# Sparse attention between two expert layers: queries rotated and turned earlier in a tile, one-hot tables made for two chunks at once

### What does this kernel compute?

```python
def _attn(x, ...):                     # x: (2, 1024, 128), after a layer norm
    c_kv = x @ W_dkv                                    # 32 wide
    q_i = (x @ idx_wq).reshape(B_, L_, 4, 64)
    k_i = x @ idx_wk
    I = einsum('bths,h->bts', relu(einsum('bthd,bsd->bths', q_i, k_i)), idx_w)
    local = (kpos >= qpos - 64 + 1) & (kpos <= qpos)
    I = where(local, inf, I); I = where(kpos > qpos, -inf, I)
    _, idx = top_k(I, 96)                               # 64 local keys and 32 far ones
    key_c, value = (c_kv @ W_uk)[bi, idx], (c_kv @ W_uv)[bi, idx]   # gathered by query
    query_c = (c_q @ W_uq); query_r = _pope(c_q @ W_qr, angles_q)   # c_q = x @ W_dq
    key_r = _pope((x @ W_kr)[bi, idx], angles_k)        # rotated by rank
    scores = (q_c . k_c + q_r . key_r) * scale          # 8 heads
    out = softmax(scores) . value
    return out @ W_out

def reference(x, ...):
    x = x + 0.5 * _ffn(_layernorm(x))
    x = x + _attn(_layernorm(x))
    return x + 0.5 * _ffn(_layernorm(x))
```

### What was edited?

On GpSimd the two halves of a tile's query rotation go from steps 1 and 2, after the division and the keys, to steps 0 and 1, ahead of the division. The turning of the rotated queries into QT stays in step 4 but stands ahead of the next queries' products and the index scores, on TensorE and on ScalarE. The one-hot comparisons take 2048 indices for one block of 128 keys instead of 1024: half 0 (chunks 0 and 1) is made in steps 2 and 3, half 1 (chunks 2 and 3) in step 4 for key blocks 0 to 3 and in step 0 of the next tile for key blocks 4 to 7. The broadcast loads of the indices are two for a tile instead of four. For tile 0 VectorE adds the gathered low parts two steps earlier. The folding of the weights on TensorE goes from before the first token transposes to before the key products.

```diff
@@ plan()
+def hot_halves(n):
+    return (0, 1) if place(n)[1] else (1,)
...
+    h_tasks = [(n, half) for n in range(NT) for half in hot_halves(n)]
...
+            if p == 4 and 0 <= n < NT:
+                a_tasks += [("QT", n, h) for h in range(2)]
             if p == 3 and 1 <= nn < NT:
                 a_tasks.append(("cq", nn))
...
             if p == 4 and 2 <= m < NT:
                 a_tasks += [("score", m, s, h) for s in range(len(halves(m))) for h in range(IDX_HEADS)]
-            if p == 4 and 0 <= n < NT:
-                a_tasks += [("QT", n, h) for h in range(2)]
@@ sync
-                    for p in chunks(m):
-                        before = [j for j in range(m) if p in chunks(j)]
+                    for half in hot_halves(m):
+                        before = [j for j in range(m) if half in hot_halves(j)]
                         if before:
-                            sp.wait_ge(hot_ready, C_AT[(before[-1], p)] + 1)
-                        part = slice(1024 * p, 1024 * (p + 1))
+                            sp.wait_ge(hot_ready, H_AT[(before[-1], half)] + 1)
+                        part = slice(2048 * half, 2048 * (half + 1))
                         sp.dma_start(idxb[:, part], idx_dram[m % 2, part].partition_broadcast(128)).then_inc(
-                            idx_loaded[p], 16)
+                            idx_loaded[half], 16)
@@ gpsimd
                 for p in range(5):
+                    if n < NT and p < 2:
+                        queries(n, p)
                     if i >= 0 and p < 4:
                         divide(i, p)
                     if n < NT and p in chunks(n):
                         far_keys(n, p)
-                    if n < NT and p in (1, 2):
-                        queries(n, p - 1)
@@ scalar
+                    if p == 4 and 0 <= n < NT:
+                        for h in range(2):
+
+                            key = ("QT", n, h)
+                            empty(key, QT[:, :, 4 * h:4 * h + 4],
+                                  ring(key)[0:96, :].rearrange("c (h t) -> c t h", h=4))
                     if p == 3 and 1 <= nn < NT:
                         compressed_out(nn)
...
                     if p == 4 and 1 <= nn < NT:
                         query_soft(nn)
-                    if p == 4 and 0 <= n < NT:
-                        for h in range(2):
-
-                            key = ("QT", n, h)
-                            empty(key, QT[:, :, 4 * h:4 * h + 4],
-                                  ring(key)[0:96, :].rearrange("c (h t) -> c t h", h=4))
@@ vector
-            def one_hot(i, p, part):
-
-                tiles = [j for j in key_tiles(i, p) if j // 2 == part]
+            def one_hot(i, half, part):
+
+                tiles = key_tiles(i, 2 * half)
                 if part == 0:
-                    dve.wait_ge(idx_loaded[p], 16 * sum(p in chunks(j) for j in range(i + 1)))
-
-                for j in tiles:
-                    ins = dve.tensor_scalar(hot[:, j, 8 * p:8 * p + 8, :].rearrange("p g q -> p (g q)"),
-                                            idxb[:, 1024 * p:1024 * (p + 1)], keyno[:, j:j + 1], None,
+                    dve.wait_ge(idx_loaded[half], 16 * sum(half in hot_halves(j) for j in range(i + 1)))
+                if part in tiles:
+                    ins = dve.tensor_scalar(hot[:, part, 16 * half:16 * half + 16, :].rearrange("p g q -> p (g q)"),
+                                            idxb[:, 2048 * half:2048 * (half + 1)], keyno[:, part:part + 1], None,
                                             ALU.is_equal)
...
                     for g in range(4):
-                        if 0 <= n < NT and p in chunks(n) and g % 2:
-                            key = ("gather", n, 2 * p + g // 2)
+                        chunk = p + chunks(0)[0] if n == 0 else p
+                        if 0 <= n < NT and chunk in chunks(n) and g % 2:
+                            key = ("gather", n, 2 * chunk + g // 2)
...
-                        if 0 <= nn < NT and p - 1 in chunks(nn):
-                            one_hot(nn, p - 1, g)
+                        if 0 <= nn < NT and p in (2, 3) and place(nn)[1]:
+                            one_hot(nn, 0, 4 * (p - 2) + g)
+                        if 0 <= nn < NT and p == 4:
+                            one_hot(nn, 1, g)
+                        if 0 <= n < NT and p == 0:
+                            one_hot(n, 1, 4 + g)
                         if 0 <= nnn < NT and p < 4:
@@ tensor
             def gather(n, p):
                 pe.wait_ge(ctab_ready, 1)
-                pe.wait_ge(hot_ready, C_AT[(n, p)] + 1)
+                pe.wait_ge(hot_ready, H_AT[(n, p // 2)] + 1)
...
             setup.turned(pe, RV)
-            setup.folded(pe, RV)
             tokens_turned(0)
...
             index_keys(3)
+            setup.folded(pe, RV)
             key_products(0)
...
+                    if p == 4 and 0 <= n < NT:
+                        queries_turned(n)
                     if p == 3 and 1 <= nn < NT:
                         queries(nn)
...
                     if p == 4 and 2 <= m < NT:
                         index_scores(m)
-                    if p == 4 and 0 <= n < NT:
-                        queries_turned(n)
```

More of the change, by code:

```diff
@@ L720, in plan @@
     v_tasks.append(("out", NT - 1))
-    return tuple({k: u for u, k in enumerate(tasks)} for tasks in (a_tasks, v_tasks, c_tasks))
+    return tuple({k: u for u, k in enumerate(tasks)} for tasks in (a_tasks, v_tasks, c_tasks, h_tasks))
 def _attn_constants():
@@ L753, in attn_phase @@
     ctx = ExitStack()
-    A_AT, V_AT, C_AT = plan()
+    A_AT, V_AT, C_AT, H_AT = plan()
     ident, identb = const["ident"], const["identb"]
@@ L814, in attn_phase @@
         idx_stored = sem("idx_stored")
-        idx_loaded = [sem(f"idx_loaded{p}") for p in range(4)]
+        idx_loaded = [sem(f"idx_loaded{half}") for half in range(2)]
         hot_ready = sem("hot_ready")
@@ L1197, in pick @@
                         picked, 1)
-            def one_hot(i, p, part):
-                tiles = [j for j in key_tiles(i, p) if j // 2 == part]
+            def one_hot(i, half, part):
+                tiles = key_tiles(i, 2 * half)
                 if part == 0:
-                    dve.wait_ge(idx_loaded[p], 16 * sum(p in chunks(j) for j in range(i + 1)))
-                for j in tiles:
-                    ins = dve.tensor_scalar(hot[:, j, 8 * p:8 * p + 8, :].rearrange("p g q -> p (g q)"),
-                                            idxb[:, 1024 * p:1024 * (p + 1)], keyno[:, j:j + 1], None,
+                    dve.wait_ge(idx_loaded[half], 16 * sum(half in hot_halves(j) for j in range(i + 1)))
+                if part in tiles:
+                    ins = dve.tensor_scalar(hot[:, part, 16 * half:16 * half + 16, :].rearrange("p g q -> p (g q)"),
+                                            idxb[:, 2048 * half:2048 * (half + 1)], keyno[:, part:part + 1], None,
                                             ALU.is_equal)
-                    if j == key_tiles(i, p)[-1]:
+                    if part == tiles[-1]:
                         ins.then_inc(hot_ready, 1)
@@ L1268, in _ @@
                     for g in range(4):
-                        if 0 <= n < NT and p in chunks(n) and g % 2:
-                            key = ("gather", n, 2 * p + g // 2)
+                        chunk = p + chunks(0)[0] if n == 0 else p
+                        if 0 <= n < NT and chunk in chunks(n) and g % 2:
+                            key = ("gather", n, 2 * chunk + g // 2)
                             ps = ring(key)[:, :].rearrange("p (g a d) -> p a g d", g=4, a=2)
-                            four = G[n % 2][:, 8 * p + 2 * g - 2:8 * p + 2 * g + 2, :]
-                            dve.wait_ge(high_out, 2 * C_AT[(n, p)] + g // 2 + 1)
+                            four = G[n % 2][:, 8 * chunk + 2 * g - 2:8 * chunk + 2 * g + 2, :]
+                            dve.wait_ge(high_out, 2 * C_AT[(n, chunk)] + g // 2 + 1)
                             dve.tensor_tensor(four, four, ps[:, 1, :, :], ALU.add).then_inc(v_emptied, 1)
-                        if 0 <= nn < NT and p - 1 in chunks(nn):
-                            one_hot(nn, p - 1, g)
+                        if 0 <= nn < NT and p in (2, 3) and place(nn)[1]:
[4 more added lines that the diff above has]
+                            one_hot(n, 1, 4 + g)
                         if 0 <= nnn < NT and p < 4:
```

### Where does the old version spend its time?

The page is one execution under the profiler, slowest core; times in us unless marked ns, Lnnn a source line. Parts: engine busy times, 40 slices in busy tenths (PEclk is TensorE's granted clock), DMA queues, the critical chain, the costliest instruction groups (busy, mean ns, idle before and its releaser), DMA issues. The chain is left out here.

```text
span 1196.6 us, 26822 instructions
## 1 busy us (share of the span) xinstructions
PE 1098.9 (92%) x8622; PEld 887.2 (74%) x8622; DVE 1020.4 (85%) x2024; ACT 686.6 (57%) x1773; POOL 568.9 (48%) x953
## 2 busy tenths in 40 slices
PE   5999999999866889899999998979868999999998
PEld 4788888888644678687877777868757888888886
DVE  7799999999778797999998979873247999999998
ACT  5555555555464566666666656656656555555554
POOL 4234343333053666776666667776632333323231
PEclk9999999999877799999999999989968999999999
DMA  2477767777211111111101111110003677677763
GB/s 56 102 150 142 159 138 161 144 148 156 49 43 45 40 40 38 39 40 34 26 26 40 40 41 39 39 38 5 4 19 60 140 153 151 141 160 143 156 146 91
DMA packets 87482, 101.12 MB, mean 85 GB/s; under 512 B 57760, under 2 KB 71264, under 8 KB 79456
## 3 DMA queue, kind: packets, MB, share of 16 engines
q1 hardware_dynamic: 86336, 99.41, 38.3%
q10 hardware_dynamic: 1056, 0.52, 0.2%
HBM read 97.40 MB, written 2.51 MB: 83 GB/s over the span
## 5 line engine op out<-in xcount | busy, mean ns | idle before, releaser
L355 ACT ACTIVATE silu_f<-bank 128x512 f32<-128x512 f32 x264 | 157.9, 598 | 245.4 <-PE bank L528 244.8
L245 POOL CAST whi_f<-raw_f 128x256 fp32r<-128x256 f32 (+1 forms) x132 | 80.3, 609 | 360.2 <-issue 263.4
L526 PE MATMUL bank<-xhi_f,whi_f 128*128 128x512 f32 x528 | 210.7, 399 | 5.4 <-DVE act_f L446 4.0
L528 PE MATMUL bank<-xhi_f,wlo_f 128*128 128x512 f32 x528 | 210.4, 398 | 0.0
L527 PE MATMUL bank<-xlo_f,whi_f 128*128 128x512 f32 x528 | 209.2, 396 | 0.0
L461 DVE TENSOR_TENSOR act_f<-gated_f,mask_f 128x512 f32<-128x512 f32 x256 | 184.3, 720 | 17.6 <-DVE gated_f L449 5.9
L466 DVE TENSOR_TENSOR alo_f<-act_f,ahi_f 128x512 fp32r<-128x512 f32 x264 | 195.7, 741 | 0.4
L449 DVE TENSOR_TENSOR gated_f<-silu_f,bank 128x512 f32<-128x512 f32 x256 | 174.6, 682 | 15.0 <-PE bank L528 10.9
L364 ACT ACTIVATE ahi_f<-act_f 128x512 fp32r<-128x512 f32 x264 | 165.1, 625 | 11.5 <-DVE act_f L446 5.6
L1206 DVE TENSOR_SCALAR hot<-idxb,keyno 128x1024 f16<-128x1024 f16 x256 | 155.3, 650 | 0.0
L1362 PE MATMUL bank<-ctab,hot 128*128 128x128 f16 x2048 | 128.0, 221 | 12.3 <-DVE G L1274 10.7
(11 more groups left out here) (187 smaller groups left out, 2015.8 us busy)
## 6 DMA issues: line engine op xcount, KB each, us to landing
mask_f<-mask_dram_f SPq DMA_DIRECT2D x124, 512.0 KB, 5.9
idxb<-idx_dram SPq DMA_DIRECT2D x60, 256.0 KB, 3.7
raw_f<-n_ffn_expert_gate_k_dram SPq DMA_DIRECT2D x64, 64.0 KB, 5.9
raw_f<-in_ffn_expert_up_k_dram SPq DMA_DIRECT2D x64, 64.0 KB, 5.6
raw_f<-n_ffn_expert_down_k_dram SPq DMA_DIRECT2D x64, 64.0 KB, 5.3
cwin<-cpad SPq DMA_DIRECT2D x80, 16.0 KB, 1.8
mask_dram_f<-weightT_f SPq DMA_DIRECT2D x4, 256.0 KB, 3.1
out_dram<-xs SPq DMA_DIRECT2D x4, 256.0 KB, 2.7
```

Source lines behind the costliest of these rows:

```text
L355: act_e.activation(silu[m % 2][:, :], gate_ps[m % 2][:, :], ACT.Silu).then_inc(silu_done, 1)
L526: pe.matmul(out, whi[slot][:, i, :], hi, start=first, stop=False)
L528: return pe.matmul(out, wlo[slot][:, i, :], hi, start=False, stop=last)
```

### How long did it take before?

| what | value |
|---|---|
| time, median of 3 | 1197.13 us (1195.59 to 1198.57) |
| profiled execution, its own time | 1198.42 us |
| profiled span | 1196.6 us |
| TensorE matmuls, busy | 1098.9 us (92%) |
| VectorE, busy | 1020.4 us (85%) |
| ScalarE, busy | 686.6 us (57%) |
| GpSimd, busy | 568.9 us (48%) |
| mean granted TensorE clock | 0.954 |

### What did the forecast say?

The prediction took the stage between 400 and 850 us as bound by TensorE, with about 34 us of waits to win. It summed 10 + 4 + 1 - 2 = 13 us to 1184 us, between 1173 and 1196.

### Faster or slower?

The kernel now needs 2.3% less time.

The kernel after takes 1168.62 us (median of 4, 1167.48 to 1172.89), the kernel before 1196.84 us beside it: a ratio of 0.9774 (95% interval 0.9748 to 0.9799), 28 us faster. The profiled execution after took 1172.89 us, the longest of its four, so the two profiled spans (1196.6 and 1171.1 us) differ by 25.5 us only and understate the gain by some 3 us.

What follows compares the result with a forecast made beforehand.

Steps and rivals of the forecast that it cites:

- two terms of the gain too small: Attention stage: 10 us from TensorE's waits for GpSimd, and 4 us from 128 longer VectorE comparisons in place of 256.
- one with the wrong sign: Start of the attention layer: folding the weights after the index scores was counted as 1 us gained.
- TensorE was the limit and that only its idle time could be won: Between 400 and 850 us: TensorE busy 415.94 of 450 us, so only about 34 us of waiting can be won.
- 10 of 29 us of GpSimd waits as won: TensorE's waits for divided P (20.1 us) and QN (8.7 us): rotating queries in steps 0 and 1 wins 10 us.
- the ring of waits: Scores, VectorE's minimum, exponentials, reciprocal, GpSimd's division, TensorE's transposes wait in a circle; this limits the GpSimd gain to 10 us.
- 13 us of VectorE's work as saved and 4 us of that as felt: One-hot comparisons: 128 of twice the length replace 256, VectorE loses 13 us of work, 4 us reach the end.
- The fixed part of a comparison: VectorE comparisons: an estimated 0.1 us saved each; a tiny instruction's 162 ns was taken as upper bound of the fixed part.
- 1 us as won by the later folding of the weights: Start of the layer: folding moves after the index scores; its 7 us mostly come back before the key products, 1 us gained.
- 2 us for comparisons in step 0: Tables of keys 4 to 7 now stand in step 0 ahead of the reciprocal, beside six picks: 2 us lost.
- the strongest way to the other side: Eight longest tiles: 20 double comparisons lengthen step 0, relief comes too late, costing 15 us; chance of slower 0.08.

### Why the direction was right and the size too small

**The main cause.** The gain comes from the order of the work on GpSimd, and only with that order do the longer comparisons of VectorE add to it. With a query rotation in steps 1 and 2 behind the division and the keys, GpSimd fell behind, and TensorE waited 27.0 us for its results in the repeating stage of the attention layer, which runs from the first to the last product with the output weights. With the rotation in steps 0 and 1, ahead of the division, 6.4 us of that are left. Two kernels that have the new comparisons and the old turning of the queries, and differ in GpSimd's order alone, took 1203.6 us with the old order and 1164.48 us with the new one. The new kernel with only GpSimd's order put back took 1261.07 us, 5.2% more than the kernel before. With the old comparisons but the new order it took 1182.37 us, so half of the 28 us was gained. The longer comparisons bring the other half, from 1182.37 to 1168.62 us. Without the new order they bring nothing (1203.6 us, against 1196.1 us for the kernel before).

**The forecast was 1184 us, 13 us less than before; measured were 1168.62 us, 28 us less.** The mechanism that it named is there. Its sum had two terms of the gain too small, and one with the wrong sign by the medians.

**The prediction said that TensorE was the limit and that only its idle time could be won.** That held in the main. In the repeating stage VectorE lost 42 us of work, while the stage became 29 us shorter, 23 us of it TensorE's idle time, which fell from 40.8 to 17.9 us. The remaining 6 us are TensorE's own busy time for the same matmuls, at a granted clock of 0.98 instead of 0.97. The prediction had no term for the clock.

**It took 10 of 29 us of GpSimd waits as won, since the ring of waits would limit the rest.** The ring is the chain from the scores through VectorE's minimum, the exponentials, the reciprocal and GpSimd's division back to TensorE. This term was mis-sized, by nearly half. With the new order and the old comparisons the repeating stage went from 473.0 to 452.0 us, 21 us, and TensorE's waits on GpSimd from 27.0 to 8.7 us. Of the 18 us removed 16 came through as less idle time of TensorE (40.8 to 24.7 us), and 5 us more as less busy time. The kernel as a whole gained 14 us, as the start of the layer became 5 us longer. By the medians some 4 us are a cost of the later folding of the weights, so that the query part by itself is worth an estimated 18 us. The discount had no row to rest on. The rows of the kernel before said that GpSimd stood idle 137.7 us before its divisions, so that the moved work could lie in idle time whole, and after the change other waits of TensorE took the place of 2 us only.

**It took 13 us of VectorE's work as saved and 4 us of that as felt.** This is the term that was mis-sized the most. Of VectorE's busy time 42.2 us went, not 13. With the new order of GpSimd some 14 us of it came through by the medians (1182.37 to 1168.62 us), 8 us by one pair of traces. The share that came through, a third, is about the share that was assumed. What was wrong is the saving. The fixed part of a comparison was put at 0.1 us from an instruction of 162 ns. The shortest durations give it as 206 ns (two of 1024 at 466 ns against one of 2048 at 726 ns), which is 26 us, and the rest of the 42 us, time above the shortest duration, was not counted at all. The Trainium skill, "VectorE: DVE Perf Modes", section "The TRN2 errata — SBUF-src ops pay a fixed extra latency per instruction", tells of a fixed cost for each such instruction and gives, for a bf16 copy at four times the plain rate, a measured fixed term of about 150 cycles at 0.96 GHz, which would be an estimated 156 ns; the 206 ns of this trace are above it, and the measurement decides.

**The two parts were added up, and they don't add.** With the new comparisons and the old query order the kernel took 1203.6 us, 0.7% more than before, though VectorE's comparisons took 110.9 us instead of 155.3. By the medians the later folding can account for some 4 of these 7.5 us. With the new query order the same comparisons were worth about 14 us. While GpSimd lagged, VectorE was busy 39.6 us less in the repeating stage and waited 46.7 us longer for scores, gathered keys and index scores. GpSimd's products for the gathered keys also took longer with the long comparisons: 600 ns each in that run and 570 ns in the new kernel, 544 ns before, and 534 ns with the new order and comparisons of 1024. That fits what the Trainium skill, "SBUF — State Buffer", section "Who interferes with whom", says of a port pair shared by VectorE and GpSimd, which in some modes of VectorE one instruction holds for its whole length while the other engine is blocked. These durations agree with it; that they are the whole of the loss in that run was not shown.

**It counted 1 us as won by the later folding of the weights.** Wrong in sign, as far as the runs tell: put back, it gave 1164.28 us against 1168.62, with overlapping intervals, and VectorE's wait for the key table at the start fell from 12.1 to 0.7 us. TensorE did start on the tokens earlier, but the key products, which the key table hangs on, moved back, and the first gather came 45.4 us behind the layer's start instead of 37.3 us before. TensorE's idle time in the start of the layer is nevertheless the same with the late and the early folding (22.8 and 22.4 us). The difference is its busy time, 74.8 against 67.8 us, at granted clocks of 0.63 and 0.70.

**It took off 2 us for comparisons in step 0, and named as the strongest way to the other side a lengthening of step 0 that would leave 1199 us.** The 1199 us did not come. The 2 us can't be told from nothing: with comparisons of 1024 in the new places the kernel took 1184.14 us, against 1182.37 us with the old places, with overlapping intervals. Nor did all of these comparisons stand ahead of the step's reciprocal, as the prediction had it: in the kernel those for the third and fourth of the four key blocks come behind it.

**The early turning of the queries had no term of its own.** It costs about 4 us: with the turning alone put back behind the index scores the kernel took 1164.48 us. VectorE waits 29.7 us for index scores with the early turning and 17.0 us with the late one, but TensorE, the limit, is idle no longer for that (17.9 and 19.6 us in the repeating stage). The loss is in TensorE's busy time, 426.1 against 421.4 us in this stage, at granted clocks of 0.98 and 1.00. Why the clock differs was not shown.

Two parts of the change thus cost together up to some 8 us. Both costs lie partly in the same start of the layer and show as its lower clock, so they may overlap; a kernel with both put back was not tried.

### What carries over to other kernels?

Where an in-order engine shows long idle times for one releaser and yet others wait for it, look at what stands behind the wait in its program: work that is ready can be put ahead of it. The waits that this removed from the limiting engine came through nearly whole here, and its busy time fell a little too. Value two relieving changes together, not one by one: the one that shortens the chain can decide whether the one that frees an engine is worth anything (here +0.7% with the old order and -1.2% with the new one). And an operation moved ahead of others on a shared ring should be ready early: the same early turning cost 4 us with the queries in time and 57 us with the queries late (1261.07 against 1203.6 us). When two kernels differ by a few us, compare the limiting engine's idle time, its busy time and its clock one by one: a longer wait of another engine need not be where the time went.

### What did the runs show of the hardware?

An fp16 comparison against a per-partition number takes 466 ns at 1024 elements and 726 ns at 2048 at the shortest, 0.25 ns for an element and 206 ns fixed, if the two parts simply add. In the two kernels with comparisons of 1024 and the new order the shortest took 457 and 461 ns, which would leave 188 and 196 ns fixed. Comparisons of 2048 elements in place of two of 1024 make the GpSimd products for the gathered keys longer, by 7% with the new order (570 against 534 ns), and GpSimd's divisions too (1023 against 923 ns).

The same matmuls of the repeating stage, about 5550, kept TensorE busy for 421.4 us at a granted clock of 1.00, 426.1 us at 0.98, 432.2 us at 0.97, 437.8 us at 0.96 and 457.8 us at 0.92. TensorE was idle in these stages for 19.6, 17.9, 40.8, 40.2 and 69.7 us. So the kernels in which it waited most mostly paid twice, in idle time and in a lower clock.
